# A fused kernel of two cross-attention and feed-forward layers: order of the first tile's work, position of the halo unit, and products of ones on TensorE

## The chip, the cores and the metric

The kernel runs on the eight cores of one Trainium2 chip. Every core runs the same program on its own 256 of the 2048 rows of x. The metric is the device time of the slowest core, in microseconds (us); lower is better. Each core has TensorE (PE), VectorE (DVE), ScalarE (ACT), GpSimd (POOL), SyncE (SP) and DMA queues. Each engine runs its own instructions in order and waits on semaphores.

## The reference

Each part adds to x (2048 x 256, float32):

```
x = x + depool(rmsnorm(layernorm(x)) @ W_in.T + b_in, rmsnorm(ctx)[:, :256], patch_lens)
x = x + bitlinear(layernorm(gelu(bitlinear(layernorm(layernorm(x)), w1, b1))), w2, b2)
x = x + attention(keys, values = halves of ctx (1601 x 512), query = layernorm(x), mask, 8 heads of 32)
x = x + bit_linear(silu(depthwise_conv(bit_linear(layernorm(x), w1), 3 taps)), w2)

bitlinear(x, w) = round(x * 127 / max|x| of its row) * dequant  @  clip(round(w / mean|w|), -1, 1) * mean|w|
```

The hidden width is 1024. The four weights are quantized on the chip, each over its whole matrix, so the mean of |w| is needed first. The convolution runs along the rows, so each core also needs the row before and the row after its own.

## The kernel before

**Tiles.** A core holds three row tiles: t = 0 and 1 with 128 rows each, and the halo (t = 2, `HALO`) with the two neighbour rows. All eight heads' keys that the mask leaves alive are in the last 400 keys; the branch `LIVE_TAIL` (4 pieces of 100 keys) is the one that runs with these inputs.

**Order.** Every engine's program is written out by hand. Semaphores with counted increments join them (`sem["q2"]`, `sem["rstd"]` and so on); a wait holds everything behind it on its engine. There is no planner. A PSUM bank is shared by several steps, so some waits only guard a bank.

**Stages.** 1. Up to 40 us: patch lengths, gather of context rows, first layer's depooling, layernorms, rounding to `q1`. 2. The first feed-forward: `q1T` (turned by TensorE, copied by ScalarE), the up products (L1270), `hidden(t)` on VectorE (L832), `gelu(t)` and `centered(t)` on ScalarE, `negative_mean`, `gained`, `variance2`, the power -0.5 on GpSimd (`rsqrt`, L371), `normed` (L853), `scaled2` (row maximum, scale), `rounded2` on ScalarE (L557), `quantized2` (L871), `turned2` (8 transposes on TensorE, L1280, copied by ScalarE, L562), `down(t)` (L1290), `second(t)` (L877). Weights are handled between: `weight_abs` on ScalarE, `weight_sum` on TensorE, `weight_scale` on VectorE (L752), `weight_round` on ScalarE or GpSimd (L389), `weight_clip` on VectorE (L761, L763). 3. Queries: `row_norm`, `rsqrt`, `queries` (L895), `query_parts` (three bf16 parts of a float32 query, turned by TensorE, L1297 and L1301, copied by ScalarE as `QA` and by VectorE as `QB`). Keys are handled the same way by `keys_turned` in six groups. 4. Attention: 17 units, 8 heads of tile 0, 8 of tile 1, and one for the halo at position `HALO_AT`. For unit u TensorE makes scores (L1373, L1375), VectorE masks them and takes the minimum (L1073), ScalarE takes exp (L600), TensorE turns the result (L1391), ScalarE copies it (L609), TensorE weighs the values (L1410). On TensorE one pass of the loop holds scores(u), the turning of u - 2 and the weighing of u - 3. Other work is laid between the units: the lists `between` and `late` give the unit before which each piece stands, one list per engine. 5. The tail: `weighted`, `third`, `last_rows`, `last_turned` (L1435, L1439), the up products of the last layer (L1458), `undone` and `taps` (the convolution, L1090 to L1102), silu, `rows_back` (L1451), row maximum and scale, `q5` (L1132), 16 transposes (L1466), 16 products (L1471), the result (L1136), two stores.

**GpSimd's queue** around the change: the second weight's rounding, the low key parts, the mask row, `X1b`, the powers of tiles 0, 1 and halo (semaphore `rstd` 6, 7, 8), the halo's three operations of layernorm (L413, L415, L417), the power of tile 0's queries (`rstd` 9), `weight_round(2)`, the halo's rounding, the power of tile 1's queries (10), `weight_round(3)`, the power of the halo's queries (11).

## Time and profile before

| | |
|---|---|
| three runs, median (lowest to highest) | 154.69 us (151.71 to 155.4) |
| the profiled execution | 151.92 us, span 150.2 us on core 5 |
| spans of cores 0 to 7 | 148.0, 145.4, 150.0, 149.5, 149.8, 150.2, 146.1, 149.5 us |
| mean granted clock of cores 0 to 7 | 0.81, 0.81, 0.75, 0.75, 0.77, 0.77, 0.79, 0.75 |
| busy, core 5 | PE 95.7, PEld 58.4, DVE 96.5, ACT 75.4, POOL 44.8 us |
| the chain that ended last | PE 39%, DVE 29%, DMA 12%, POOL 8%, issue 7%, ACT 4% |

PE is TensorE's matmul part and PEld its weight load, which overlaps it. The granted clock is the share of TensorE's full 2.4 GHz. In the rows, "out<-in" names what an instruction writes and reads, `arena` is a memory shared by many short-lived tiles, `banks` is PSUM, and `xN` is a count. A matmul's end is modelled, so its time holds some latency; the starts of successive ones tell the rate. "[idle before <-X]" is idle time of the engine and what ended it.

### The profile page before, as it was taken

The page shows a single profiled execution, that of the slowest core. Times are in us where ns is not written, and L with a number is a line of the kernel's source. Part 1 is how long each engine was busy: PE and PEld are TensorE (multiplying, and loading weights), DVE is VectorE, ACT ScalarE, POOL GpSimd, SP SyncE. Part 2 cuts the span into 40 slices and gives each one's busy share as a digit, 9 for nine tenths or more (in the row PEclk, how much of TensorE's full clock was granted, in tenths as well). Part 3 has the DMA queues.
Part 4 walks back from the last instruction along what each step waited for, and adds up shares of the span by engine and source line. Part 5 has one row for each costly group of instructions (what it writes and reads, how often), then busy time and mean ns, then how long its engine had stood idle before and what let it go on. Part 6 is the DMA issues. An engine that isn't in the chain of part 4 may idle for free.

```text
span 150.2 us, 1878 instructions; the slowest of 8 cores (145.4 to 150.2 us)
## 1 busy us (share of the span) xinstructions
PE 95.7 (64%) x586; PEld 58.4 (39%) x586; DVE 96.5 (64%) x269; ACT 75.4 (50%) x140; POOL 44.8 (30%) x64
## 2 busy tenths in 40 slices
PE   0137669970691202666799999999999428535191
PEld 0124154530321102444255666656646226213170
DVE  0768425599699889558695236558561772999921
ACT  0033247279934997982255266545546204564550
POOL 6005914011299445955440000103100011661000
PEclk9999999999568555555555699999999855765559
DMA  2797634999992000000000000000000000000002
GB/s 81 192 309 66 63 129 85 285 387 243 253 342 90 0 0 0 0 0 7 0 0 0 0 7 0 0 0 0 4 0 0 0 0 0 0 2 0 0 11 79
DMA packets 7907, 9.89 MB, mean 66 GB/s; under 512 B 1828, under 2 KB 6852, under 8 KB 7892
## 3 DMA queue, kind: packets, MB, share of 16 engines
q1 hardware_dynamic: 5556, 8.14, 18.1%
q10 hardware_dynamic: 2144, 0.98, 5.0%
q0 software_dynamic: 192, 0.59, 1.1%
q8 instruction: 7, 0.11, 0.3%
q14 instruction: 8, 0.07, 0.1%
HBM read 9.44 MB, written 0.26 MB: 65 GB/s over the span
## 4 chain that ended last, share of the span: by engine, by line
PE 39%; DVE 29%; DMA 12%; POOL 8%; issue 7%; ACT 4%; DVEq 0%; PEldq 0%; POOLq 0%; ACTq 0%
PE banks L1410 12%; PE banks L1391 7%; DMA arena<-in_ctx,idx 5%; DMA Krow<-in_k 5%; PE banks L1375 4%; PE banks L1373 4%; DVE arena L832 3%; POOL rc L371 2%; DVE arena L1098 2%; PE banks L1471 2%; DMA lens_i<-in_lens 2%; POOL arena L417 2%; DVE W L761 2%; DVE arena L1090 2%; ACT arena L645 2%
## 5 line engine op out<-in xcount | busy, mean ns | idle before, releaser
L1410 PE MATMUL banks<-arena,V 100*32 100x128 f32 x128 | 18.7, 294 | 0.0
L609 ACT ACTIVATE arena<-banks 100x512 f32<-100x512 f32 (+1 forms) x17 | 9.7, 573 | 16.7 <-PE banks L1391 16.5
L1073 DVE CUSTOM_DVE_ANT_0 arena<-banks,masktail 128x400 f32<-128x400 f32 (+1 forms) x17 | 9.7, 569 | 12.7 <-PE banks L1375 12.5
L371 POOL TENSOR_TENSOR rc<-r,halfpow 128x1 f32<-128x1 f32 (+3 forms) x6 | 6.7, 1108 | 35.4 <-DVE r L1042 14.6
L1410 PEld LDWEIGHTS banks<-arena,V 100*32 100x32 f32 x128 | 13.6, 117 | 3.8 <-issue 3.3
L600 ACT ACTIVATE arena<-arena,mn 128x400 f32<-128x400 f32 (+1 forms) x17 | 10.6, 623 | 6.9 <-DVE mn L1073 6.9
L1391 PE MATMUL banks<-ident,arena 128*100 128x128 f32 (+1 forms) x68 | 12.2, 309 | 0.3 <-PE banks L1406 0.3
L1391 PEld LDWEIGHTS banks<-ident,arena 128*100 128x100 f32 (+1 forms) x68 | 7.6, 143 | 4.8 <-issue 2.7
L389 POOL TENSOR_SCALAR staged<-staged,wrec 128x2048 f32<-128x2048 f32 x3 | 5.9, 1971 | 9.0 <-DVE wrec L752 9.0
L371 POOL TENSOR_TENSOR rp<-r,halfpow 128x1 f32<-128x1 f32 (+1 forms) x3 | 1.6, 541 | 21.9 <-DVE r L887 21.9
L1373 PE MATMUL banks<-KA,QA 128*128 128x400 bf16 x16 | 6.5, 408 | 2.1 <-issue 1.1
L1280 PE MATMUL banks<-ident,q 128*128 128x128 bf16 (+1 forms) x24 | 2.4, 259 | 8.3 <-DVE q L871 8.3
L478 ACT ACTIVATE W<-staged 128x2048 bf16<-128x2048 f32 x4 | 7.6, 1894 | 0.0
L1451 PE MATMUL banks<-ident,arena 128*128 128x128 f32 x16 | 4.0, 398 | 4.8 <-ACT arena L642 4.8
L645 ACT ACTIVATE arena<-arena,convb,convw 128x256 f32<-128x256 f32 x8 | 4.7, 598 | 4.3 <-DVE arena L1090 4.1
L1375 PE MATMUL banks<-KB,QB 64*128 64x400 bf16 x16 | 6.5, 404 | 0.0
L489 ACT ACT_TABLE_LOAD x1 | 1.3, 1283 | 10.0 <-issue 10.0
L1290 PE MATMUL banks<-W,q2T 128*128 128x256 bf16 (+1 forms) x24 | 4.8, 366 | 2.4 <-ACT q2T L562 2.4
L374 POOL DMA_INDIRECT arena<-in_ctx,idx x3 | 3.1, 1028 | 10.2 <-DVE idx L723 9.6
L1199 PE MATMUL banks<-arena 128*128 128x256 f32 (+1 forms) x12 | 5.6, 642 | 0.8 <-ACT arena L509 0.8
L545 ACT ACTIVATE arena<-arena 128x512 f32<-128x512 f32 (+1 forms) x6 | 3.7, 624 | 4.5 <-DVE arena L832 4.5
L1280 PEld LDWEIGHTS banks<-ident,q 128*128 128x128 bf16 (+1 forms) x24 | 1.8, 123 | 9.1 <-DVE q L871 9.0
(231 smaller groups left out, 249.7 us busy)
## 6 DMA issues: line engine op xcount, KB each, us to landing
staged<-in_w SPq DMA_DIRECT2D x4, 1024.0 KB, 11.6
row_h<-in_b SPq DMA_DIRECT2D x1, 512.0 KB, 9.7
row_h<-in_ln_g SPq DMA_DIRECT2D x1, 512.0 KB, 8.9
row_h<-in_ln_b SPq DMA_DIRECT2D x1, 512.0 KB, 10.7
Krow<-in_k SPq DMA_DIRECT2D x1, 400.0 KB
V<-in_v SPq DMA_DIRECT2D x1, 400.0 KB
KTtail<-in_kT SPq DMA_DIRECT2D x1, 400.0 KB, 14.4
X<-in_x SPq DMA_DIRECT2D x1, 384.0 KB, 5.3
```

What stands on the lines that cost most here:

```text
L371: g.tensor_tensor(out, var, halfpow[0:out.shape[0], 0:out.shape[1]], ALU.pow).then_inc(sem["rstd"], 1)
L389: g.tensor_scalar(Wst[i], Wst[i], wrec[:, i:i + 1], ROUND, ALU.mult, ALU.add).then_inc(sem["wround_last"], 1)
L478: A.activation(W16[i][:, :], Wst[i][:, :], ACT.Abs, accum_out=asum[:, i:i + 1]).then_inc(sem["wabs"], 1)
L600: A.activation(Ex[0:n, u % 2, :], Sc[0:n, u % 2, :], ACT.Exp, bias=mn[0:n, u:u + 1], scale=-1.0, accum_out=esum[0:n, u:u + 1]).then_inc(se ...
L609: A.activation(ET[0:kw, i % 2, 0:b - a, 0:n], bank(4 + i % 2)[0:kw, 0:(b - a) * P].rearrange("p (a n) -> p a n", n=P)[:, :, 0:n], ACT.Copy ...
L645: A.activation(cv0[:, c, :], hh[:, c, 1:1 + ROWS], ACT.Identity, bias=convb[:, c:c + 1], scale=convw[:, c, 1:2]).then_inc(sem["cv0"], 1)
L1073: V_.tensor_tensor_reduce(Sc[0:n, u % 2, a * kw:b * kw], bank(i % 2)[0:n, 0:(b - a) * kw], mask[0:n, a * kw:b * kw], 1.0, 3.0e38, ALU.add, ...
L1199: M(psX[t][0:n, :], zT0[:, k, cols[t]], WinT[:, k, :], start=k == 0, stop=False)
L1373: M(o, QA[:, t, h, :], KA[:, h, :], start=True, stop=False)
L1375: last = M(o, QB[r, t, h // 2, :], KB[r, h // 2, :], start=False, stop=True)
L1391: last = TR(bank(4 + i % 2)[0:kw, (j - a) * P:(j - a) * P + n], Ex[0:n, u % 2, j * kw:(j + 1) * kw], ident[0:n, 0:n])
L1410: last = M(o, v[:, h * DH:(h + 1) * DH], ET[0:kw, i % 2, j - a, :], start=first, stop=final)
```

## The change

What it does, engine by engine:

- ScalarE turns the three `q1T` copies into one. The first up products wait for this copy; the wait for the second weight's scale moves to the halo's up products.
- VectorE: `hidden(1)` stands right behind `hidden(0)`; the second weight's clip is cut into two halves for its first pass, laid between later steps. Tile 0 alone goes through `scaled2`, `quantized2`, `second`, `row_norm`, `queries` and `query_parts`. Tile 1's and the halo's later pieces stand between the attention units.
- ScalarE: the same for `rounded2(1)`, `turned2(1)`, and the key copies are laid between.
- GpSimd: the powers' order and their semaphore counts change; the halo's three operations come behind the power of tile 0's queries.
- TensorE: `turned2(1)` and `down(1)` move into attention, before units 3 and 4, `query_parts(1)` into unit 7. `keep_busy(count, i)` issues that many bf16 products of a 128x128 tile of ones with itself into bank i, read by nobody: 110 before attention, 24 in it, 121 behind it.
- The halo's unit moves from position 13 to 15, and banks are given out anew.

```
-HALO_AT = 13
+HALO_AT = 15
...
-        K_BANKS = (3, 4, 2, 0, 1, 7)
+        K_BANKS = (3, 4, 2, 0, 1, 4)
-        WSUM_BANK = (0, 0, 6)
+        Q2_BANK = (6, 6, 3)
+        WSUM_BANK = (0, 7, 3)
+        RSTD2, RSTD3 = (6, 7, 9), (8, 10, 11)
...
             g.tensor_tensor(Klow, heads(Krest[0:KW, :, :]), Kmiddle, ALU.subtract).then_inc(sem["Kl"], 1)
+            pool.wait_ge(ld["ld_rowh"], 48)
+            rsqrt(RSTD2[0], rc2[:, 0:1], r2[:, 0:1])
             pool.wait_ge(ld["ld_mrow"], 16)
...
                 g.tensor_tensor(X1b[0:n, t, :], X1[0:n, t, :], b2[0:n, :], ALU.add).then_inc(sem["X1b"], 1)
-            for t in range(TILES):
-                rsqrt(6 + t, rc2[:, t:t + 1], r2[:, t:t + 1])
-            rsqrt(8, rc2[0:2, HALO:NT], r2[0:2, HALO:NT])
-            pool.wait_ge(sem["rstd"], 8)
+            rsqrt(RSTD2[1], rc2[:, 1:2], r2[:, 1:2])
+            rsqrt(RSTD3[0], rp3[:, 0:1], r3[:, 0:1])
+            rsqrt(RSTD2[HALO], rc2[0:2, HALO:NT], r2[0:2, HALO:NT])
+            pool.wait_ge(sem["rstd"], RSTD2[HALO])
             pool.wait_ge(sem["t2"], 1)
-            pool.wait_ge(ld["ld_rowh"], 48)
             wh = w2[0:2, HALO % 2, :]
             g.tensor_tensor(wh, wh, ln2_b[0:2, :], ALU.add).then_inc(sem["w2h"], 1)
-            rsqrt(9, rp3[:, 0:1], r3[:, 0:1])
             weight_round(2)
+            rsqrt(RSTD3[1], rp3[:, 1:2], r3[:, 1:2])
             g.tensor_scalar(t2[0:2, HALO % 2, :], w2[0:2, HALO % 2, :], sc2[0:2, HALO:NT], ROUND, ALU.mult, ALU.add).then_inc(sem["t2"], 1)
-            rsqrt(10, rp3[:, 1:2], r3[:, 1:2])
+            rsqrt(RSTD3[HALO], rp3[0:2, HALO:NT], r3[0:2, HALO:NT])
             weight_round(3)
-            rsqrt(11, rp3[0:2, HALO:NT], r3[0:2, HALO:NT])
...
-            q1T_bank = (5, 6, 7)
-            for t in range(NT):
-                n = N_OF[t]
-                act.wait_ge(sem["q1T_ps"], t + 1)
-                A.activation(q1T[:, :, t * P:t * P + n], bank16(q1T_bank[t])[:, 0:DK * n].rearrange("p (k n) -> p k n", k=DK), ACT.Copy).then_inc(sem["q1T"], 1)
+            act.wait_ge(sem["q1T_ps"], NT)
+            A.activation(q1T[:, :, :], bank16(5)[:, 0:DK * COLS].rearrange("p (k n) -> p k n", k=DK), ACT.Copy).then_inc(sem["q1T"], 1)
...
                 act.wait_ge(sem["q2T_ps"], t + 1)
-                A.activation(q2T[:, t, :, 0:n], bank16(6)[:, 0:HK * n].rearrange("p (k n) -> p k n", k=HK), ACT.Copy).then_inc(sem["q2T"], 1)
+                A.activation(q2T[:, t, :, 0:n], bank16(Q2_BANK[t])[:, 0:HK * n].rearrange("p (k n) -> p k n", k=HK), ACT.Copy).then_inc(sem["q2T"], 1)
             gelu(0)
+            keys_turned(2)
+            centered(0)
             gelu(1)
-            centered(0)
-            keys_turned(2)
+            weight_abs(2)
+            keys_turned(3)
+            rounded2(0)
+            centered(1)
+            keys_turned(4)
+            turned2(0)
             gelu(2)
             A.activation(warm[:, :], halfpow[:, 0:1], ACT.Exp).then_inc(sem["a_step"], 1)
-            centered(1)
+            keys_turned(5)
+            weight_abs(3)
             centered(2)
-            rounded2(0)
-            weight_abs(2)
-            turned2(0)
-            rounded2(1)
-            weight_abs(3)
-            turned2(1)
-            for g in range(3, KGROUPS):
-                keys_turned(g)
             queries_turned(0)
...
-                between = [(5, lambda: queries_turned(1)), (8, lambda: turned2(HALO))]
+                between = [(0, lambda: rounded2(1)), (3, lambda: turned2(1)), (7, lambda: queries_turned(1)), (11, lambda: turned2(HALO))]
...
                 settled()
-                dve.wait_ge(sem["rstd"], 6 + t)
+                dve.wait_ge(sem["rstd"], RSTD2[t])
                 step(V_.scalar_tensor_tensor(w2[:, t, :], u2[:, t, :], rc2[:, t:t + 1], ln2_b, ALU.mult, ALU.add))
-            def scaled2(t):
+            def largest2(t):
                 n = N_OF[t]
                 step(V_.tensor_reduce(am2[0:n, t:t + 1], w2[0:n, t % 2, :], AX.X, ALU.max, apply_absolute_value=True))
+            def scaled2(t):
+                n = N_OF[t]
+                if t != 1:
+                    largest2(t)
                 settled()
...
                 n = N_OF[t]
-                dve.wait_ge(sem["rstd"], 9 + t)
+                dve.wait_ge(sem["rstd"], RSTD3[t])
                 step(V_.tensor_scalar(rq3[0:n, t:t + 1], rp3[0:n, t:t + 1], -float(DH) ** -0.5, None, ALU.mult))
...
             hidden(0)
-            weight_clip(1)
             hidden(1)
             gained(0)
+            variance2(0)
+            weight_clip_half(1, 0)
+            negative_mean(1)
+            normed(0)
+            marks["w2"] = steps[0]
+            scaled2(0)
+            weight_clip_half(1, 1)
+            quantized2(0)
+            weight_clip_low(1)
+            gained(1)
             hidden(2)
-            negative_mean(1)
-            variance2(0)
-            normed(0)
-            negative_mean(2)
-            scaled2(0)
             variance2(1)
-            gained(1)
             normed(1)
-            variance2(HALO)
-            quantized2(0)
-            scaled2(1)
-            quantized2(1)
             second(0)
             row_norm(0, X2, "X2", 1, bn3, mv3, r3)
+            largest2(1)
+            negative_mean(2)
             queries(0)
             query_parts(0)
-            weight_scale(2, 2)
-            settled()
-            dve.wait_ge(ld["ld_c2"], 16)
-            step(V_.tensor_scalar(wq4e[0:2, :], wq[0:2, 2:3], tab["edge"][0:2, :], None, ALU.mult))
+            scaled2(1)
             queries_turned(0)
-            scaled2(HALO)
+            def edge_weight():
+                settled()
+                dve.wait_ge(ld["ld_c2"], 16)
+                step(V_.tensor_scalar(wq4e[0:2, :], wq[0:2, 2:3], tab["edge"][0:2, :], None, ALU.mult))
...
-                between = [(1, lambda: second(1)), (1, lambda: row_norm(1, X2, "X2", 2, bn3, mv3, r3)), (2, lambda: queries(1)), (3, lambda: query_parts(1)),
-                           (4, lambda: quantized2(HALO)), (6, lambda: queries_turned(1)), (10, lambda: second(HALO)), (10, lambda: row_norm(HALO, X2, "X2", 3, bn3, mv3, r3)),
-                           (8, lambda: weight_clip(2)), (14, lambda: weight_clip(3)), (11, lambda: queries(HALO)), (12, halo_queries)]
-                late = [(11, lambda: weighted(0)), (12, lambda: inverted(0)), (13, lambda: third(0)), (13, lambda: row_norm(0, X3, "X3", 1, bn4, mv4, r4))]
+                between = [(1, lambda: quantized2(1)), (2, lambda: weight_scale(2, 2)), (2, edge_weight), (3, lambda: variance2(HALO)),
+                           (4, lambda: second(1)), (4, lambda: row_norm(1, X2, "X2", 2, bn3, mv3, r3)), (5, lambda: queries(1)), (6, lambda: query_parts(1)),
+                           (8, lambda: queries_turned(1)), (9, lambda: scaled2(HALO)), (10, lambda: weight_clip(2)), (11, lambda: quantized2(HALO)),
+                           (12, lambda: second(HALO)), (12, lambda: row_norm(HALO, X2, "X2", 3, bn3, mv3, r3)), (13, lambda: queries(HALO)), (14, halo_queries),
+                           (16, lambda: weight_clip(3))]
+                late = [(11, lambda: weighted(0)), (12, lambda: inverted(0)), (14, lambda: third(0)), (15, lambda: row_norm(0, X3, "X3", 1, bn4, mv4, r4))]
                 dve.wait_ge(sem["maskneg"], 1)
...
+            def keep_busy(count, i):
+                for _ in range(count):
+                    M(bank(i)[:, 0:P], ones16[:, :], ones16[:, :], start=True, stop=True)
             pe.wait_ge(sem["set0"], STRI)
...
             def keys_turned(g):
-                if g >= 3:
-                    pe.wait_ge(sem["hp"], {3: 1, 4: 2, 5: 5}[g])
+                if g == KGROUPS - 1:
+                    pe.wait_ge(sem["Kab_v"], 1)
+                elif g >= 3:
+                    pe.wait_ge(sem["hp"], {3: 1, 4: 2}[g])
                 o = bank16(K_BANKS[g])
...
-            q1T_bank = (5, 6, 7)
             for t in range(NT):
                 for k in range(DK):
-                    last = TR(bank16(q1T_bank[t])[:, k * n:(k + 1) * n], q1[0:n, t, k * P:(k + 1) * P], ident16[0:n, 0:n])
+                    last = TR(bank16(5)[:, k * COLS + t * P:k * COLS + t * P + n], q1[0:n, t, k * P:(k + 1) * P], ident16[0:n, 0:n])
                 last.then_inc(sem["q1T_ps"], 1)
...
                 n = N_OF[t]
-                pe.wait_ge(sem["q1T"], (1, 2, 3)[t])
+                pe.wait_ge(sem["q1T"], 1)
                 if t == 0:
                     pe.wait_ge(sem["X1"], NT)
+                elif t == HALO:
                     pe.wait_ge(sem["wrec"], 2)
-                elif t == HALO:
                     pe.wait_ge(sem["Kab"], 1)
...
                 n = N_OF[t]
+                if t == HALO:
+                    pe.wait_ge(sem["QB"], TILES)
                 pe.wait_ge(sem["q2"], t + 1)
                 for k in range(HK):
-                    last = TR(bank16(6)[:, k * n:(k + 1) * n], q2[0:n, t % 2, k * P:(k + 1) * P], ident16[0:n, 0:n])
+                    last = TR(bank16(Q2_BANK[t])[:, k * n:(k + 1) * n], q2[0:n, t % 2, k * P:(k + 1) * P], ident16[0:n, 0:n])
                 last.then_inc(sem["q2T_ps"], 1)
                 n = N_OF[t]
-                if t == HALO:
+                if t == 1:
+                    pe.wait_ge(sem["wrec"], 4)
+                elif t == HALO:
                     pe.wait_ge(sem["QA"], TILES)
...
                 M(bank(3)[0:2, D:2 * D], tab["selq"][0:2 * HEADS, :], atth[0:2 * HEADS, :], start=True, stop=True).then_inc(sem["halo_ps"], 1)
+            pe.wait_ge(sem["hp"], 4)
+            keep_busy(14, 5)
+            pe.wait_ge(sem["v_step"], marks["w2"])
+            keep_busy(16, 5)
+            pe.wait_ge(sem["sc2"], 1)
+            keep_busy(12, 5)
+            pe.wait_ge(sem["t2"], 1)
+            keep_busy(9, 5)
             turned2(0)
-            pe.wait_ge(sem["hp"], 2 * NT)
+            keep_busy(11, 5)
             pe.wait_ge(sem["Kab"], 2)
             down(0)
-            turned2(1)
-            down(1)
+            keep_busy(8, 5)
+            pe.wait_ge(sem["X2"], 1)
+            keep_busy(9, 5)
+            pe.wait_ge(sem["rstd"], RSTD3[0])
+            keep_busy(9, 5)
+            pe.wait_ge(sem["zq"], 1)
+            keep_busy(13, 5)
+            pe.wait_ge(sem["Kab"], KGROUPS - 1)
+            query_parts(0)
+            keep_busy(9, 6)
+            pe.wait_ge(sem["hp"], 2 * NT)
             weight_sum(2, 2)
-            pe.wait_ge(sem["Kab_v"], 1)
-            query_parts(0)
-            pe.wait_ge(sem["Kab"], KGROUPS - 1)
             pe.wait_ge(ld["ld_v"], 16)
...
-                between = [(2, lambda: pe.wait_ge(sem["wrec"], 4)),
-                           (5, lambda: query_parts(1)), (7, lambda: turned2(HALO)), (10, lambda: down(HALO)), (12, halo_queries)]
+                between = [(3, lambda: turned2(1)), (4, lambda: down(1)), (7.5, lambda: query_parts(1)), (11, lambda: turned2(HALO)),
+                           (12, lambda: down(HALO)), (14, halo_queries)]
                 late = [(12, lambda: weighted_rows(0)), (19, halo_rows)]
...
                             piece()
+                    if u == HEADS:
+                        keep_busy(8, 6)
                     if u < len(us):
                         scores(u)
+                    if u == 1 or u == 2:
+                        keep_busy(8, 6)
                     if ng == 1 and 0 <= u - 2 < len(us):
                         turn_and_weigh(u - 2)
+                    for at_u, piece in between:
+                        if at_u == u + 0.5:
+                            piece()
                     if 0 <= u - 3 < len(us):
...
                     last_turned(i, t)
+                    if i == 0:
+                        keep_busy(28, 7)
+                        pe.wait_ge(sem["rstd"], 13)
+                        keep_busy(30, 7)
+                keep_busy(10, 7)
                 pe.wait_ge(sem["q4T"], NT)
...
                     rows_back(c)
+                    if c == 1:
+                        keep_busy(14, 5)
+                    elif c == 3:
+                        keep_busy(10, 5)
+                    elif c == 5:
+                        pe.wait_ge(sem["hh"], HK - 1)
+                        keep_busy(3, 2)
+                keep_busy(14, 2)
+                pe.wait_ge(sem["sc5"], 1)
+                keep_busy(8, 2)
+                pe.wait_ge(sem["t5"], 1)
+                keep_busy(4, 2)
                 for i in range(2 * TILES):
                     for k in range(HK // 2):
```

## Rows read from the trace of the kernel before

**Rows 1.** Spans of the cores: us from first to last instruction, mean granted clock.
```profile
core 0: 148.0 us, clock 0.812
...
core 5: 150.2 us, clock 0.772
```

**Rows 2.** Core 5, windows: us, busy of PE PEld DVE ACT POOL, granted clock, DMA.
```profile
47.50:70.00 22.50, 8.33 (x62) 6.04 (x62) 17.02 (x40) 19.04 (x29) 13.20 (x10) 0.50 0.00 1
...
70.00:85.00 15.00, 13.77 (x55) 7.33 (x55) 9.75 (x27) 5.15 (x14) 4.44 (x4) 0.50 0.00 0
...
85.00:119.00 34.00, 32.30 (x227) 20.67 (x225) 19.10 (x62) 18.56 (x44) 2.45 (x2) 1.00 0.00 1
...
133.00:146.50 13.50, 7.92 (x42) 5.91 (x43) 9.85 (x24) 6.72 (x11) 2.07 (x3) 0.50 0.01 4
```

**Rows 3.** Core 0: the score products of line 1373, and a window.
```profile
L1373 PE MATMUL banks<-KA,QA x16: 329/343/541, 71.5 to 107.1; 128*128 128x400 bf16 x16
...
78.75:85.00 6.25, 6.25 (x49) 4.18 (x48) 4.25 (x15) 4.59 (x11) 0.00 (x0) 0.99 0.00 0
```

**Rows 4.** The chain of waits, core 5: start us, us, what.
```profile
40.24 1.02 PE banks L1270 x2
...
42.89 2.53 DVE W L761
...
70.16 0.52 PE banks L1373
```

**Rows 5.** Instructions in order of time, core 5, before the first score.
```profile
46.26 1.39 DVE L832 SCALAR_TENSOR_TENSOR arena<-banks,dq,row_h 128x512 f32<-128x512 f32 x2
...
51.49 1.28 DVE L853 SCALAR_TENSOR_TENSOR arena<-arena,rc,row_h 128x1024 f32<-128x1024 f32 x1 [0.74 <-POOL rc L371]
...
55.37 1.22 ACT L557 ACTIVATE arena<-arena,roundcol,sc 128x1024 f32<-128x1024 f32 x1
...
58.52 1.03 PE L1280 MATMUL banks<-ident,q 128*128 128x128 bf16 x8 [7.68 <-DVE q L871]
...
60.76 1.86 PE L1290 MATMUL banks<-W,q2T 128*128 128x256 bf16 x8 [1.21 <-ACT q2T L562]
...
63.09 0.47 DVE L877 SCALAR_TENSOR_TENSOR XB<-banks,dq,X1b 128x256 f32<-128x256 f32 x1
```

**Rows 6.** The chain of waits in attention, core 5.
```profile
78.69 0.45 PE banks L1373
...
82.44 0.97 PE banks L1297 x8
...
90.93 0.28 PE banks L1373
...
93.04 0.28 PE banks L1373
...
115.62 0.52 PE banks L1322 x2
```

**Rows 7.** The chain of waits on GpSimd before the first score.
```profile
58.99 1.19 POOL arena L413
...
62.69 2.67 POOL arena L417
...
65.36 0.52 POOL rp L371
```

**Rows 8.** Instructions in order of time: queries and GpSimd's weight rounding.
```profile
66.09 0.41 DVE L895 TENSOR_SCALAR arena<-XB,mv,rq 128x256 f32<-128x256 f32 x1
...
74.86 1.97 POOL L389 TENSOR_SCALAR staged<-staged,wrec 128x2048 f32<-128x2048 f32 x1
...
75.10 1.88 DVE L895 TENSOR_SCALAR arena<-XB,mv,rq 128x256 f32<-128x256 f32 x1
```

**Rows 9.** Instructions in order of time, the end of the tail.
```profile
141.93 1.89 PE L1466 MATMUL banks<-ident,arena 128*128 128x128 bf16 x16 [3.02 <-DVE arena L1132]
...
143.61 3.34 PE L1471 MATMUL banks<-W,arena 128*128 128x256 bf16 x16
```

12 lines of the change are left out of this document (10 added, 2 removed).

## The prediction, made before the changed kernel had run

> **What bounds the kernel now.** I read the cores' spans first, then the windows, then the chain of waits, then the instructions in order of time around the places that the diff touches. No engine is full over the span; the chain changes its owner by stage. Core 5, the slowest, spans 150.2 us, and core 0 two less, although core 0 gives its first score later [rows 1]. The windows tell why [rows 2]: from 47.5 to 85 us TensorE has the lower of its two clock levels (0.50, 1.2 GHz), from 85 to 119 the higher (1.00, 2.4 GHz), and it is low again in nearly all of the tail. Core 0's 16 products L1373 (one per unit of a tile) run from 71.5 to 107.1, and its level is high from 78.75 on [rows 3]; core 5's begin at 70.16.
>
> Up to the first score (70.16) the chain goes through VectorE, ScalarE and GpSimd, TensorE mostly waits [rows 4, 5]. In attention (70.2 to 117.3, 47.1 us) TensorE is the bound: it is busy 32.30 us of 34 in the long window [rows 2]. One unit takes 82.44 - 78.69 = 3.75 us at the low level and 93.04 - 90.93 = 2.11 us at the high one [rows 6], so a microsecond spent low gives back 1 - 2.11/3.75 = 0.44. In the tail VectorE's convolution holds the chain, and TensorE again at its end [rows 9].
>
> **The change, part 1: up to the first score.** Three copies of the turned queries become one, and the first products no longer wait for the second weight's scale: they start about 0.4 us ahead of 40.24 [rows 4]. The large step is that the clipping of the second weight (2.53 us on VectorE [rows 4]) and its idle time no longer stand before hidden(1): it starts straight behind hidden(0), near 42.5 instead of 46.26 [rows 5]. Half of the clip is then laid into VectorE's wait for GpSimd's power. normed(0) comes at about 47.1 instead of 51.49, and ScalarE's rounding at 50.1 instead of 55.37, later than it could, since weight_abs(2) and a copy of keys are now queued ahead of it. down(0) comes near 54.8 instead of 60.76: 6.0 us gained [rows 5]. VectorE then gives some back: gained(1), hidden(2), variance2(1) and normed(1) now stand ahead of second(0). At 1.28 + 1.39 + 0.14 + 1.28 us and 0.5 for the power between [rows 5, 7], all taken from the same operations of tile 0 and the old places, second(0) starts at about 58.6 instead of 63.09, so 4.5 us are left. Behind it, the halo's three GpSimd operations (58.99 to 62.69 + 2.67 us [rows 7]) no longer stand in front of the power of tile 0; the gain of about 1 us is used up by largest2(1) (1.2 us) on VectorE, which hides the power. The turned query parts (8 transposes took 0.97 us low [rows 6]) save some 0.5 at the high level. Before first scores I keep **-5.2**: 70.16 becomes 65.0. The moved DMAs are none, and the weights had landed long before.
>
> **Part 2: attention.** Terms against the 47.1 us of core 5.
> - Clock: TensorE's work between 70.16 and 85 is the 15.0 us less about 1.4 of waits, 13.5; times 2.11/3.75 it is 7.6: **-5.9**.
> - turned2(1) and down(1) move in. They took 1.03 and 1.86 us low [rows 5]; at 0.56 that is **+1.6**.
> - 24 products of ones. No row shows them. The nearest are the 8 bf16 transposes of 128x128 in 1.03 us [rows 5]: 0.12 each at the low level, 0.07 at the high one by the ratio of the units. **+1.7** as an upper value; where TensorE waits anyway, 0.
> - down(1) at unit 4 waits for ScalarE's copy of the turned q2, queued behind an exp and a copy: **+0.9**.
> - With a quick TensorE the first three units are bound by the round over VectorE and ScalarE: **+1.1** (0 to 2).
> - **GpSimd's queue.** variance2(HALO) now comes at unit 3, and behind its power are queued the three halo operations (6.4 us from 58.99 to 65.36 [rows 7]) and weight_round(2) (1.97 [rows 8]); only then comes the power of tile 1. From unit 3 that is 0.9 + 6.4 + 2.0 + 0.6 = 9.9 us, while VectorE reaches queries(1), which waits for it, two units later, after some 6.4. VectorE stops for 3.5 us with scores of unit 5 behind it; TensorE has work for about half of that: **+1.8** (0 to 3.5).
> - HALO_AT 15: halo_rows at position 19 stands right behind weigh(15) now, and weigh(16) is queued behind it. Before, three units lay between, and TensorE ran 115.62 without a wait [rows 6]. Now it waits for a reciprocal, a 0.43 product and the semaphores: **+1.2**.
>
> Sum -5.9 + 1.6 + 1.7 + 0.9 + 1.1 + 1.8 + 1.2 = **+2.4**. The clock is regained, and the work moved in and three new waits take it. That the level is high when attention begins I take as likely, not as given: between 47.5 and 65 the level was low in each stretch where TensorE mostly waited [rows 2], and the 110 products fill only a part of those waits. But if it falls, the products take 0.12 us each, and 13 of them, 12 transposes and 9 more (4.1 us) stand without a gap right before the first score.
>
> **Part 3: the tail.** The last 16 transposes and 16 products take 143.61 + 3.34 - 141.93 = 5.0 us low [rows 9]; the high level takes away 2.5, of which ScalarE's four copies keep 0.5: -2.0. The turning of the last rows, the first of the up products and the last rows_back save 0.8, 0.3 and 0.5. The 121 products of ones must fit into waits: the 28 + 30 around the power of tile 1 take 4.1 us high, in a gap of 4.5 us (118.5 to 123), so they just fit; low they take 7.0, 2.5 too many. I charge 0.3. **-3.3**.
>
> **Sum:** 151.92 - 5.2 + 2.4 - 3.3 = **145.8** against the profiled execution's own time (span 150.2 and 1.7 around it). The lowest of the shown runs (151.71) agrees with it, the median (154.69) is 2.8 above; I put a third of that on top: **146.7**.
>
> **A rule against the change.** On core 5 queries(1) took 1.88 us where queries(0) took 0.41, and it ended with the weight_round that ran beside it (74.86 + 1.97 = 76.83, against 76.98) [rows 8]: one engine kept the other out. The Trainium skill, "SBUF — State Buffer", on the engine side's ports, says that VectorE and GpSimd share one pair as an exclusive lock for the whole instruction, and the trace agrees with 1.88 against 0.41 us. The change lays 6.4 us of GpSimd's two-input operations beside attention's VectorE work, so the new wait above can grow.
>
> **The rivals.**
> - *Neither late power nor slow start* (0.16): the two terms 1.8 and 1.1 fall away, because GpSimd's operations end sooner beside an idle VectorE: **142.9**.
> - *GpSimd and VectorE keep each other out* (0.08): three 0.65 us score reductions and a 1.3 us rounding are added to the queue in front of tile 1's power, about +2.9: **148.7**.
> - *The high level is lost in one place* (0.14): attention starts low for 7 to 8 us, as core 0 did [rows 3]: 8 x 0.44 = 3.5, less some wait that it hides; or it is lost in the convolution, where TensorE waits much, and the 2.5 us at the end stay. About **149**. In both places (0.07): **152**. For it speaks that the level was low wherever TensorE waited [rows 2].
> - *Slower* (0.09): attention begins low and rises only with the dense block of 12 transposes, as on core 5, where the high level began at 85, after the block at 82.44 [rows 2, 6]. That block moved from unit 5 to unit 7.5. TensorE's work until there is 7.5 x 3.75 + 2.9 + 24 x 0.12 = 34 us low instead of 19 high, +14.5; the waits of 2.7 hide behind it. 145.8 + 11.8 = **157.6**. It decides once attention is low for more than (6.1 + 3.0)/0.44 = 21 us. Against it: core 0 rose earlier [rows 3], and 34 dense operations stand before the first score.
> - *Forecast*: 0.46.
>
> **How the numbers follow.** A measurement of this kernel can tell about 2% from no change: below 148.9 is faster on the scale of 151.9, above 155.0 slower. Faster: 0.46 + 0.16, and half of the 148.7 and 149 cases, 0.12: 0.74. Slower: the last rival and a little of the case at 152, 0.09. Same: the rest, 0.17. The range reaches from under the best rival (142.9, less a TensorE that fills no gap with products) to the case at 152: 141.5 to 152.5; only the slow rival and edges are outside.
>
> **What would show it.** The granted clock at 60 to 65 us and from the first score on, on all cores; first L1373 product at 65 (core 5 of before 70.2); the start of down(0) 6 us ahead; VectorE waiting for GpSimd's rp in unit 5 (3 to 4 us), with weight_round ahead of it; TensorE waiting for the halo's product just before the last weigh; the last products at 0.11 instead of 0.21 us each. The forecast falls if attention is longer than 51 us with a high clock, if the granted level falls between 119 and 137, or if the first score comes after 67.

## The result, and the profile after

The changed kernel took **145.91 us** (median of four runs, 145.56 to 147.23) beside 154.12 us for the kernel before in the same session: ratio **0.957**, 95% interval 0.946 to 0.969. Forecast were 146.7 us in a range of 141.5 to 152.5, and faster with 0.74. Some executions run in a slower state, in which the cores of one die are longer at a lower granted clock: the medians below are over all executions, the ratios and their intervals leave such ones out, and the traces of e5 and e6 are of executions that count as such.

Spans and granted clock of three cores, from the list by core:

```profile
core 0: 143.2 us, clock 0.914
...
core 4: 145.4 us, clock 0.894
core 5: 141.6 us, clock 0.892
```

The granted clock was 0.75 to 0.81 before. The slowest core is now core 4; its windows (engine columns as in [rows 2]):

```profile
47.50:67.25 19.75, 11.55 (x125) 10.21 (x126) 15.04 (x32) 15.24 (x25) 6.44 (x8) 0.83 0.13 48
...
70.00:85.00 15.00, 13.65 (x112) 9.42 (x109) 7.45 (x28) 8.29 (x20) 8.88 (x6) 1.00 0.00 1
85.00:114.00 29.00, 26.57 (x185) 16.65 (x182) 19.70 (x55) 14.99 (x35) 4.16 (x4) 1.00 0.00 1
114.00:119.50 5.50, 5.02 (x56) 4.96 (x57) 4.05 (x17) 0.60 (x2) 0.70 (x1) 0.69 0.00 0
...
132.00:138.75 6.75, 6.23 (x44) 5.16 (x45) 6.37 (x18) 2.75 (x5) 0.38 (x1) 0.50 0.00 0
```

Attention, 67.36 to 114.0 us, runs at the high level from end to end, and so it does on the other seven cores. The tail does not: here it is low for most of 114 to 118 and from 132 to 138.75, and each of the other cores has a low stretch between 122 and 137 us too.

One core of one execution hides too much, so I cut each core's span at the same four points: first up product, first score product, VectorE's copy of the last tile's weighed values (the end of attention), last output value (the starts of these instructions). Means over the eight cores of the profiled execution, in us; the experiments stand in the same table:

| kernel | to up products | to first score | attention | tail | store | span | median time | ratio to before |
|---|---|---|---|---|---|---|---|---|
| before | 40.19 | 29.86 | 45.62 | 29.48 | 3.41 | 148.56 | | |
| changed | 39.84 | 24.68 | 46.64 | 27.34 | 3.97 | 142.46 | 145.91 | 0.957 |
| e1_no_products | 40.06 | 24.36 | 46.99 | 29.71 | 3.35 | 144.47 | 148.53 | 0.976 |
| e2_none_before_attention | 39.86 | 24.23 | 47.78 | 27.40 | 3.71 | 142.97 | 146.64 | 0.963 |
| e6_none_in_attention | 39.65 | 24.15 | 48.84 | 27.31 | 3.59 | 143.54 | 150.70 | 0.989 |
| e2b_none_in_tail | 39.54 | 24.64 | 46.67 | 29.53 | 3.56 | 143.94 | 148.42 | 0.970 |
| e4_old_order_with_products | 39.96 | 29.59 | 43.26 | 27.35 | 3.73 | 143.89 | 147.97 | 0.967 |
| e3_power_first | 39.56 | 24.46 | 50.04 | 27.36 | 3.96 | 145.39 | 150.64 | 0.989 |
| e5_halo_14 | 39.64 | 25.34 | 47.30 | 27.35 | 3.91 | 143.54 | 147.76 | 0.959 |
| e7_power_first_halo_14 | 39.52 | 24.19 | 55.53 | 27.33 | 3.57 | 150.14 | 154.89 | 1.021 |
| e8_power_before_rounding | 38.94 | 24.56 | 46.15 | 27.42 | 3.91 | 140.99 | 144.24 | 0.947 |
| e9_fewer_in_tail | 39.38 | 24.16 | 46.66 | 27.71 | 3.66 | 141.57 | 146.37 | |
| e10_power_first_40_products | 39.02 | 24.61 | 49.26 | 27.39 | 3.76 | 144.05 | 147.72 | 0.969 |
| e11_rounding_after_parts | 39.04 | 24.17 | 45.88 | 27.42 | 3.98 | 140.49 | 143.79 | 0.941 |

Where a kernel's clock was the same on all its cores, attention agreed between them within 0.2 us, so this column tells tenths; the ratios' intervals are about 0.01 wide to each side (0.03 for e2b), so most of the changed kernel's variants overlap with it there, and what parts them is read from the stages.

The change therefore brought 5.2 us up to the first score and 2.1 in the tail, and lost 1.0 in attention and 0.6 at the store.

**Up to the first score.** Core 5 in order of time:

```profile
41.77 1.53 DVE L841 SCALAR_TENSOR_TENSOR arena<-banks,dq,row_h 128x512 f32<-128x512 f32 x2 [0.17 <-PE banks L1295]
...
46.09 1.48 DVE L862 SCALAR_TENSOR_TENSOR arena<-arena,rc,row_h 128x1024 f32<-128x1024 f32 x1
...
49.25 1.24 ACT L558 ACTIVATE arena<-arena,roundcol,sc 128x1024 f32<-128x1024 f32 x1 [0.71 <-DVE sc L676]
...
53.74 1.03 PE L1321 MATMUL banks<-W,q2T 128*128 128x256 bf16 x8 [0.33 <-ACT q2T L563]
...
56.45 0.48 DVE L891 SCALAR_TENSOR_TENSOR XB<-banks,dq,X1b 128x256 f32<-128x256 f32 x1
...
63.44 0.33 PE L1420 MATMUL banks<-KA,QA 128*128 128x400 bf16 x1
```

These are the rows that answer to [rows 5]: hidden(1), normed(0), rounding, down(0), second(0), and the first score of [rows 3, 4]. They stand 4.5, 5.4, 6.1, 7.0, 6.6 and 6.7 us ahead of core 5 before, whose first up product in turn was 1.3 us later (40.24 against 38.94).

Core 4 gave its first score at 67.36. Two waits for transfers explain it; core 0 has the second of them too (1.76 us), the other six cores have neither:

```profile
43.05 2.73 DVE L841 SCALAR_TENSOR_TENSOR arena<-banks,dq,row_h 128x512 f32<-128x512 f32 x4 [3.06 <-DMA row_h<-in_ln_b]
...
50.64 1.91 ACT L482 ACTIVATE W<-staged 128x2048 bf16<-128x2048 f32 x1 [2.25 <-DMA staged<-in_w]
```

A row of layernorm and a weight landed late for the work that now wants them. The stage took 27.2 us there and 23.6 to 25.3 elsewhere; it is the slowest core for that reason alone. In the kernel before, no core waits for a transfer in this stage, and it takes 29.6 to 29.9 us on all eight. The second wait comes with the new order: `weight_abs(2)` (L482) stood behind tile 0's rounding and ran at 55.78 us on core 4; now it stands ahead of it and has to wait for the weight until 50.64. Both waits return on some cores in the traces of e2b, e3, e5 and e8, up to 4.3 us long.

**The late power in attention**, core 4, GpSimd, VectorE and TensorE:

```profile
71.08 0.54 POOL L377 TENSOR_TENSOR rc<-r,halfpow 2x1 f32<-2x1 f32 x1 [8.64 <-DVE r L857]
...
73.65 1.03 PE L1321 MATMUL banks<-W,q2T 128*128 128x256 bf16 x8 [0.70 <-ACT q2T L563]
...
75.43 2.34 POOL L423 TENSOR_TENSOR arena<-arena,row_h 2x1024 f32<-2x1024 f32 x1
...
76.04 0.57 DVE L1091 CUSTOM_DVE_ANT_0 arena<-banks,masktail 128x400 f32<-128x400 f32 x1
...
77.76 1.96 POOL L395 TENSOR_SCALAR staged<-staged,wrec 128x2048 f32<-128x2048 f32 x1
79.70 0.54 POOL L377 TENSOR_TENSOR rp<-r,halfpow 128x1 f32<-128x1 f32 x1
80.27 0.15 DVE L907 TENSOR_SCALAR rq<-rp 128x1 f32<-128x1 f32 x1 [3.65 <-POOL rp L377]
80.46 0.41 DVE L909 TENSOR_SCALAR arena<-XB,mv,rq 128x256 f32<-128x256 f32 x1
...
81.42 0.34 PE L1420 MATMUL banks<-KA,QA 128*128 128x400 bf16 x1 [0.51 <-DVE mn L1091]
...
85.94 0.33 PE L1420 MATMUL banks<-KA,QA 128*128 128x400 bf16 x1 [0.79 <-ACT QA L567]
...
112.29 0.59 PE L1353 MATMUL banks<-arena,c 16*2 16x256 f32 x2 [0.84 <-DVE arena L982]
```

VectorE stops 3.65 us for the power, as forecast, but TensorE loses only 0.51 us to it. With q2T (0.70), QA (0.79), the halo's product (0.84) and a stop of 0.7 for tile 1's rounded rows these are the main stops of the stage.

### The profile page after: what moved, and what is told of

The parts are those of the page before. It is cut to its first block, busy times and chain, and to the rows that moved or that the text cites. A ratio compares the mean times of both kernels' runs of the same rounds, so it can differ in the third digit from the quotient of the medians.

```text
span 145.4 us, 2384 instructions; the slowest of 8 cores (140.9 to 145.4 us)
## 1 busy us (share of the span) xinstructions
PE 101.7 (70%) x840; PEld 70.5 (48%) x841; DVE 94.1 (65%) x270; ACT 74.8 (51%) x138; POOL 41.3 (28%) x64
## 4 chain that ended last, share of the span: by engine, by line
PE 26%; DVE 20%; DMA 18%; issue 12%; SPq 8%; POOL 7%; ACT 5%; DVEq 0%; PEldq 0%; ACTq 0%; POOLq 0%
DMA staged<-in_w 12%; PE banks L1165 6%; PE banks L1457 5%; DMA arena<-in_ctx,idx 5%; SPq L343 3%; PE banks L1438 3%; SPq L340 2%; DVE arena L1116 2%; SPq L342 2%; DVE arena L1091 2%; DVE arena L1108 2%; ACT arena L645 2%; POOL arena L421 2%; DMA lens_i<-in_lens 1%; POOL staged L395 1%
## 5 line engine op out<-in xcount | busy, mean ns | idle before, releaser
L1165 PE MATMUL banks<-ones 128*128 128x128 bf16 x255 | 23.0, 257 | 8.4 <-DVE arena L862 3.3
L1165 PEld LDWEIGHTS banks<-ones 128*128 128x128 bf16 x255 | 19.9, 119 | 10.7 <-DVE arena L862 3.5
L1457 PE MATMUL banks<-arena,V 100*32 100x128 f32 x128 | 17.0, 276 | 0.0
L377 POOL TENSOR_TENSOR rc<-r,halfpow 128x1 f32<-128x1 f32 (+3 forms) x6 | 4.2, 708 | 41.1 <-DVE r L857 17.4
L1457 PEld LDWEIGHTS banks<-arena,V 100*32 100x32 f32 x128 | 12.7, 109 | 2.9 <-issue 2.8
L1091 DVE CUSTOM_DVE_ANT_0 arena<-banks,masktail 128x400 f32<-128x400 f32 (+1 forms) x17 | 9.5, 565 | 5.4 <-PE banks L1422 4.7
L1438 PE MATMUL banks<-ident,arena 128*100 128x128 f32 (+1 forms) x68 | 10.6, 278 | 0.1
L482 ACT ACTIVATE W<-staged 128x2048 bf16<-128x2048 f32 x4 | 7.6, 1899 | 2.2 <-DMA staged<-in_w 2.2
L1438 PEld LDWEIGHTS banks<-ident,arena 128*100 128x100 f32 (+1 forms) x68 | 6.6, 127 | 3.6 <-ACT arena L600 1.9
L1420 PE MATMUL banks<-KA,QA 128*128 128x400 bf16 x16 | 5.4, 338 | 1.3 <-ACT QA L567 0.8
L841 DVE SCALAR_TENSOR_TENSOR arena<-banks,dq,row_h 128x512 f32<-128x512 f32 (+1 forms) x6 | 4.1, 739 | 3.1 <-DMA row_h<-in_ln_b 3.1
L1422 PE MATMUL banks<-KB,QB 64*128 64x400 bf16 x16 | 5.4, 340 | 0.0
```

The lines of the kernel that those rows point to most:

```text
L482: A.activation(W16[i][:, :], Wst[i][:, :], ACT.Abs, accum_out=asum[:, i:i + 1]).then_inc(sem["wabs"], 1)
L1091: V_.tensor_tensor_reduce(Sc[0:n, u % 2, a * kw:b * kw], bank(i % 2)[0:n, 0:(b - a) * kw], mask[0:n, a * kw:b * kw], 1.0, 3.0e38, ALU.add, ...
L1165: M(bank(i)[:, 0:P], ones16[:, :], ones16[:, :], start=True, stop=True)
L1420: M(o, QA[:, t, h, :], KA[:, h, :], start=True, stop=False)
L1422: last = M(o, QB[r, t, h // 2, :], KB[r, h // 2, :], start=False, stop=True)
L1438: last = TR(bank(4 + i % 2)[0:kw, (j - a) * P:(j - a) * P + n], Ex[0:n, u % 2, j * kw:(j + 1) * kw], ident[0:n, 0:n])
```

## The experiments

Each edit starts from the changed kernel unless it is said otherwise; attention and the other stages are those of the table.

**What the products do, and what the order does.** First without any product:

```
 def keep_busy(count, i):
-    for _ in range(count):
-        M(bank(i)[:, 0:P], ones16[:, :], ones16[:, :], start=True, stop=True)
+    return
```

> The changed kernel with all 255 products of ones taken out; every wait, the new order and the halo at 15 stay. Theory A (the order brings the first score forward, the products bring the clock): the first score comes at 63.5 to 68 us as in the changed kernel, but the granted level is low (0.50) when attention begins and for 8 us or more of it, and low again from its end; attention (first score to the copy of the last tile's weighed values) takes 50 to 54 us instead of 46.6; the time is 149 to 153 us. Theory B (the products do nothing, the denser order holds the clock by itself): the mean granted clock stays near 0.90 and the time at 145 to 147. Theory C (the order does nothing, all comes from the clock): the first score comes near 70 and the time at 153 or more.

The ratio was 0.976 (0.963 to 0.989), the median 148.53 us. Windows of core 5, whose first score comes at 65.65:

```profile
64.00:68.00 4.00, 3.63 (x18) 1.82 (x15) 1.92 (x7) 2.76 (x4) 0.00 (x0) 0.50 0.02 4
68.00:73.00 5.00, 5.00 (x24) 3.33 (x24) 2.10 (x11) 2.92 (x9) 3.07 (x3) 0.50 0.01 2
74.00:110.00 36.00, 34.57 (x248) 22.50 (x245) 24.24 (x70) 19.25 (x46) 8.96 (x7) 1.00 0.00 1
```

Attention starts low, and the level rises at about 73 us with no product at all; on the eight cores that is 4.4 to 7.6 us behind the first score. The stage takes 47.0 us on every core, only 0.35 more than with the products, and not the 50 to 54 that I gave to theory A. The order alone brings the 5.5 us up to the first score, as that theory had it. The products' part in the whole is the tail's 2.4 us and these 0.35, less 0.6 at the store. Then the products of one stretch at a time:

```
-    keep_busy(...)      (the ten calls between "hp" >= 4 and the first score)
+    pass
```

> The changed kernel without the 110 products that stand ahead of attention; the 24 in it and the 121 behind it stay. Theory A: the level is low from about 50 us to some 5 to 10 us into attention, which gets 2 to 4 us longer than 46.6; the first score is at most 0.6 us later (12 transposes at the low level); time 147.5 to 150. Theory B (the products in attention's first units and its own work bring the clock up at once): within 0.7 us of the changed kernel, 145.2 to 146.6.

Ratio 0.963 (0.953 to 0.973). Up to the first score nothing is lost without them; in attention 1.1 us, which is less than the 2 to 4 of theory A and more than theory B allows. It is also 0.8 us more than with no product at all (e1): both start low, but here the 16 products of units 1 and 2 stand in that low stretch. The same cut in the tail:

> The changed kernel without the 121 products behind attention. Theory A as I predicted it: the tail (copy of the last tile's values to the end of the span, 31.4 us on core 4) gets 2 to 3.5 us longer, as the last 16 transposes and 16 products run at the low level (5.0 us instead of 3.4); time 147.5 to 149.5. Rival: the products of the tail cost by standing in the way (0.35 us where the 58 ran low) nearly what they bring; time 145.3 to 147.

Ratio 0.970 (0.941 to 0.999). The tail is 2.2 us longer, as expected and on every core (29.2 us or more, against 27.5 or less): that is where the products pay. And in attention alone:

> The changed kernel without the 24 products in attention (units 1, 2 and 8); the others stay. If they cost what I charged (1.7 us; 24 x 0.057 = 1.4 by the profile after), attention falls to 45.0 to 45.4 us with the level still high. If they lie in waits, it stays at 46.4 to 46.7. Rival: they hold the level, and without them it falls to 0.50 in the first units: 47.5 to 50.

The median was 150.70 us, ratio 0.989 (0.983 to 0.995). The mean of the cores' attention is 1.85 us longer than without any product; the ratio too is worse than 0.976, though the two intervals overlap. Cores 0, 2 and 5 kept 46.6 us, core 6 47.0, core 3 47.8, and cores 1, 4 and 7 took 52.0. The same window of core 1 and, below it, of core 2:

```profile
82.75:96.00 13.25, 12.62 (x58) 7.20 (x59) 6.71 (x16) 4.61 (x13) 1.11 (x1) 0.57 0.01 2
```

```profile
82.75:96.00 13.25, 12.58 (x96) 8.44 (x93) 10.31 (x24) 6.67 (x17) 3.60 (x3) 1.00 0.00 1
```

Up to there both issue the same instructions in the same times; at unit 8 TensorE then waits 1.3 us for QA with nothing before the wait, and on three cores its level falls some 1.5 us later, for 13.6 us: 58 matmuls instead of 96. So the level was lost, as the rival had it, but at unit 8 and not in the first units. It is no accident of this execution: in all twelve, cores of 144 us or less with a granted clock of 0.88 or more stand beside cores of 145 us or more with 0.88 or less, each time other ones and on both dies. Cores 0, 2 and 5 show the price of the 24 products at the high level: nothing (46.6 with and without).

Attention with and without the two groups of products: none 47.0 us, only the 24 in it 47.8, only the 110 ahead of it 48.8, both 46.6. Either group alone makes it longer, and both together gain 0.35. For this stage the products are worth little to this order, and one group without the other is worse than none.

Then the other half, the kernel before with products at the corresponding waits:

```
 (kernel before)
+    keep_busy(14, 5) ... keep_busy(16, 5) ... keep_busy(12, 5) ...
     turned2(0) ... down(0)
     turned2(1)
     down(1)
+    keep_busy(...) at X2, rstd, zq, behind query_parts(0), units 1 and 2, and in the tail as in the changed kernel
```

> The kernel before, in its old order and with the halo at 13, with 247 products of ones put into the corresponding waits: 110 ahead of attention, 16 in units 1 and 2, 121 behind it. Theory A: the first score stays near 70; attention begins high and takes about 43 us instead of 47 (13.5 us of its work at 0.56); the tail saves 1.5; time 146.5 to 149.5. Theory C (all comes from the clock): 144.5 to 146.5, as the changed kernel. Rival (the old order's waits are too long for these counts, the level falls all the same): 151 to 154.

Ratio 0.967 (0.954 to 0.979), as theory A had it. It starts attention as late as before (29.59) and runs it in 43.26 us, at the high level but for 3.4 us on core 0. So the clock is worth 2.4 us in attention to the old order, and at the same clock the new order costs 3.4 there: it is shorter by 4.9 before attention, of which it keeps 1.5. The two halves of the change do not add: by the mean span the products alone (e4) bring 4.7 us, the order alone (e1) 4.1, both 6.1.

**The late power.** What if tile 1's power stands ahead of the halo's three operations?

```
     rsqrt(RSTD2[HALO], rc2[0:2, HALO:NT], r2[0:2, HALO:NT])
+    rsqrt(RSTD3[1], rp3[:, 1:2], r3[:, 1:2])
     ...
     weight_round(2)
-    rsqrt(RSTD3[1], rp3[:, 1:2], r3[:, 1:2])
```

> The changed kernel with GpSimd's queue put otherwise: the power for tile 1's queries stands ahead of the halo's three operations and the weight's rounding, nothing else changes. If the late power is a wait on the path as I forecast (1.8 us), VectorE's 3.6 us wait ahead of queries(1) goes below 0.7 and attention, 46.6 us on every core of the changed kernel, falls to 44.6 to 45.2. Rival: TensorE has work queued for most of that wait (the profile shows it idle only 0.5 us ahead of the next scores, and 0.8 ahead of the first of tile 1), so attention falls by 0.3 to 1.3, to 45.3 to 46.3.

The opposite of a gain: attention 50.04 us, kernel 150.64 us. Core 2, VectorE, GpSimd and TensorE in order of time:

```profile
73.77 0.56 DVE L1091 CUSTOM_DVE_ANT_0 arena<-banks,masktail 128x400 f32<-128x400 f32 x1
73.78 2.34 POOL L422 TENSOR_TENSOR arena<-arena,row_h 2x1024 f32<-2x1024 f32 x1
...
74.26 2.16 DVE L917 CAST QPa<-arena 128x512 bf16<-128x512 f32 x1
76.20 2.41 POOL L424 TENSOR_TENSOR arena<-arena,row_h 2x1024 f32<-2x1024 f32 x1
76.45 2.45 DVE L919 TENSOR_TENSOR qrest<-arena,QPa 128x256 f32<-128x256 f32 x1
78.60 2.13 POOL L395 TENSOR_SCALAR staged<-staged,wrec 128x2048 f32<-128x2048 f32 x1
78.93 2.08 DVE L921 CAST QPa<-qrest 128x512 bf16<-128x512 f32 x1
...
81.07 1.03 PE L1328 MATMUL banks<-ident,QPa 128*128 128x128 bf16 x8 [3.22 <-DVE QPa L921]
```

L917, L919 and L921 take 0.42 to 0.43 us each where GpSimd is idle, and here 2.16, 2.45 and 2.08; each ends 0.3 us behind the GpSimd instruction that ran beside it. That is the 1.88 us of [rows 8] three times over. The Trainium skill, "SBUF — State Buffer", section "SBUF: two separate sides", states that GpSimd and VectorE operations of certain forms, those with two inputs in SBUF among them, take a shared port pair as an exclusive lock for the whole instruction. The trace agrees with 2.45 us for 0.42 at L919, which has two such inputs. The scores' reduction L1091, one of whose inputs is in PSUM, takes its usual 0.56 us beside the same GpSimd work. Here it started first; but in the changed kernel it starts 0.6 us into a GpSimd operation on every core and still takes 0.57 (core 4 above, 76.04). Nor does every operation on SBUF alone wait: the small aggregate of the layernorm (L899) takes 0.18 us beside the same GpSimd operations as elsewhere.

TensorE waits 3.22 us, and its level falls behind the wait (3.5 us on core 2, 7 on cores 1, 3 and 7). To part the two costs, 40 products went into that wait:

```
     for at_u, piece in between:
         if at_u == u + 0.5:
+            keep_busy(40, 6)
             piece()
```

> The earlier experiment with the power taken first (attention 50.0 us, 3.4 more than the changed kernel), with 40 products of ones put into TensorE's wait of 3.2 us for tile 1's first query parts, ahead of these transposes. It parts the two costs of that run: VectorE's operations locked out by GpSimd's, and the low clock of 3.5 us that came behind TensorE's wait. The 40 products take 2.3 us at the high level (0.057 each), inside the wait. If the lock is the main cost, VectorE delivers as late as before, TensorE still resumes there at the same time, and only the work done at the low level (about 3.3 us of it, half of which comes back) is saved: attention 48.4 us, 47.8 to 49.0. If the fallen level was the whole cost: 46.6 to 47.2. If neither, because TensorE's level falls all the same: 50.0.

Core 2, TensorE, and a window:

```profile
77.48 2.40 PE L1165 MATMUL banks<-ones 128*128 128x128 bf16 x40
80.87 0.62 PE L1328 MATMUL banks<-ident,QPa 128*128 128x128 bf16 x8 [0.99 <-DVE QPa L921]
```

```profile
82.00:90.00 8.00, 7.21 (x55) 4.84 (x53) 5.68 (x14) 5.43 (x13) 1.10 (x1) 1.00 0.00 1
```

The level stays high and attention is 49.26 us, 0.3 above the range that I gave to the lock as the main cost. Of the 3.4 us that the power's early place costs, 2.6 stay when the level holds, and I put them down to the lock; 0.8 are the level.

If the lock is the cause, the halo's work must keep its place beside an idle VectorE, and the power may pass only the rounding:

```
+    rsqrt(RSTD3[1], rp3[:, 1:2], r3[:, 1:2])
     weight_round(2)
-    rsqrt(RSTD3[1], rp3[:, 1:2], r3[:, 1:2])
```

> The changed kernel, with one GpSimd step swapped: the power of tile 1's queries is taken after the halo's three normalising operations and before the 2 us rounding of the third weight, instead of behind it. If GpSimd and VectorE lock each other out, which is what the run with the power first pointed to, this gives nothing: the power comes 2.0 us earlier, VectorE starts its normalised queries 2.0 us earlier, and the second of its two operations then takes 1.9 us instead of 0.41 beside the rounding, so that the first cast of tile 1's queries starts within 0.4 us of where it stood. Attention (first score to the copy of the last tile's weighed values, mean over the cores) 46.6 us, 46.3 to 47.0; the kernel 146, within 1% of the changed one. The rival, that only the halo's operations lock VectorE out, and the rounding does not: the casts start 1.5 to 2.0 us earlier, attention falls to 45.6 or less where TensorE waited for them. A third, that any VectorE work beside GpSimd costs more than it saves: attention 48 or more.

```profile
75.48 1.96 POOL L395 TENSOR_SCALAR staged<-staged,wrec 128x2048 f32<-128x2048 f32 x1
75.70 1.89 DVE L909 TENSOR_SCALAR arena<-XB,mv,rq 128x256 f32<-128x256 f32 x1
```

(Core 2.) As expected the subtraction takes 1.89 us instead of 0.41 and eats most of the 2.0 us; 0.5 is left, which takes TensorE's wait of 0.51 us away. Attention is 46.15 us on the mean, 46.1 to 46.3 on every core, slightly better than the 46.3 to 47.0 that I gave. The ratio is 0.947 (0.934 to 0.959).

Last, the rounding goes where VectorE is idle, and the parts one unit earlier:

```
     rsqrt(RSTD3[1], rp3[:, 1:2], r3[:, 1:2])
+    pool.wait_ge(sem["QB"], TILES)
     weight_round(2)
 TensorE:  (7.5, query_parts(1)) -> (6.5, ...);  VectorE: (8, queries_turned(1)) -> (7, ...);  ScalarE: (7, queries_turned(1)) -> (6, ...)
```

> On top of the run with the power before the rounding (attention 46.15 us on the mean of the cores): GpSimd's rounding of the third weight now waits until VectorE has copied tile 1's turned query parts, where VectorE was idle for 2.2 us, and these parts are made one unit earlier (6.5 instead of 7.5). If the lock between GpSimd and VectorE is the only thing that held the queries back, VectorE's 1.89 us subtraction is 0.41 again, the casts start 1.5 us earlier, and the rounding keeps nobody out. TensorE, which was the bound and waited for QA only 0.8 us, gives back at most that: the wait for QA goes, up to 0.8 us for QPa comes in at the earlier place. Attention 45.8 us, 45.3 to 46.2; kernel 144. The rival, that TensorE gains the whole 1.5 us: 44.7. The third, that the earlier place makes TensorE wait longer for QPa than it saved for QA, and its level falls behind the wait: 47 or more.

```profile
72.76 0.41 DVE L910 TENSOR_SCALAR arena<-XB,mv,rq 128x256 f32<-128x256 f32 x1
...
74.97 0.62 PE L1329 MATMUL banks<-ident,QPa 128*128 128x128 bf16 x8 [0.80 <-DVE QPa L922]
...
76.47 1.97 POOL L395 TENSOR_SCALAR staged<-staged,wrec 128x2048 f32<-128x2048 f32 x1 [3.94 <-DVE QB L930]
```

(Core 2.) All three things happen: 0.41 us again, the wait for QA gone, one of 0.80 us for QPa in its stead. Attention 45.88 us. This kernel has the lowest median, **143.79 us, ratio 0.941** (0.929 to 0.952), though the interval overlaps with the changed kernel's; attention takes 45.8 to 46.0 us on the eight cores, against 46.6 to 46.7. The rest of its lead in the median lies in the first stages, which these edits do not touch, and is not claimed.

**The halo's place.** HALO_AT 15 back to 14:

> The changed kernel with the halo's unit at 14 instead of 15. As forecast, TensorE's wait for the halo's product (0.8 us in the profile, forecast 1.2) goes, and attention falls from 46.6 to 45.6 to 46.0 us. Rival: the halo's queries are not ready for unit 14 and the wait only moves there: 46.4 to 47.5.

The wait for the halo's product went, and core 2 shows another in its place:

```profile
PE banks L1416 <- DVE QH L937: 0.6, 1, 0.6
```

Attention was 47.30 us against 46.64, on every core and at the high level, so the rival held: position 15 costs 0.84 us at its end and is still the better one in attention. The kernel's ratio, 0.959 (0.948 to 0.970), does not part the two. This edit, the power first and no products in attention together:

> The changed kernel with all three edits: power of tile 1 first, halo at 14, no products in attention. If the three gains add up: attention 44.0 to 45.2 us and the time 1.3 to 2.5 us below the changed kernel's 145.9, 143.4 to 144.6. Rival: one wait hides another, or the level falls: 145.3 or more.

This is slower than the kernel before: 154.89 us, ratio 1.021 (1.010 to 1.032), and attention takes 55.5 us instead of 44.0 to 45.2. Core 2:

```profile
83.00:100.00 17.00, 16.42 (x74) 9.40 (x72) 8.10 (x22) 6.56 (x16) 1.10 (x1) 0.50 0.01 1
```

TensorE is busy and low for 17 us (the low stretch is 20.5 us long); seven of eight cores show it, and only core 6 (49.7 us of attention) rises early. It is the price of my slower rival, reached another way.

**The burst in the tail.**

```
     keep_busy(28, 7)
     pe.wait_ge(sem["rstd"], 13)
-    keep_busy(30, 7)
+    keep_busy(14, 7)
```

> The changed kernel with 14 instead of 30 products after the last tile's power at the start of the tail (42 instead of 58 in that gap). On cores that enter the tail at TensorE's low level, where 58 products took 4.8 to 4.9 us and the first real product of the gap's end started 0.35 to 0.45 us after its input, that delay goes; on cores at the high level the products left end some 1 us before the input. If the products need not fill the gap to its end, the tail (copy of the last tile's weighed values to the last output value, mean over the cores) is 27.34 less 0.1 to 0.2, 27.1 to 27.3. If the level falls because the last 16 are missing, the tail is longer by what the 12 up products and what follows lose: 28.0 or more, up to 29.5 as with no products at all in the tail. Attention unchanged at 46.6.

The median was 146.37 us beside 152.04 of before; there is no interval for it. Six cores have a tail of 27.4 to 27.5 us as before the edit, cores 3 and 4 one of 28.4. The first 12 up products on core 4 and, below it, on core 2:

```profile
119.54 2.44 PE L1517 MATMUL banks<-q4T,W 128*128 128x258 bf16 x12
```

```profile
117.20 1.74 PE L1517 MATMUL banks<-q4T,W 128*128 128x258 bf16 x12
```

On core 4 they fell into a low stretch. Neither branch of the expectation holds for all cores; with 58 products no core lost this, and their known harm is small (core 4 below).

## Why the prediction came out, and which terms did not

The total was 0.8 us off, and the sign was right. Several terms were mis-sized, and the errors partly cancel: attention came out 2.9 us better than its term, the tail 1.2 and the store 0.6 worse, and the slowest core lost some 3 us to transfers that no term had. That the total lies so near is in part luck.

**Up to the first score, -5.2: measured -5.5** from the start of the measured span (70.05 to 64.52 on the mean). hidden(1), normed(0), the rounding and down(0) stand 2.8, 7.1, 10.3 and 14.8 us behind the first up product on core 5; forecast were 2.7, 7.3, 10.3 and 15.0. The missed term is second(0): 17.5 instead of 18.8. I charged gained(1), hidden(2), variance2(1), a power and normed(1) behind down(0), but the first two had been done while VectorE waited for it. Half of that was given back: from second(0) to the first score it took 7.0 us, not 6.4.

**Attention, +2.4 against core 5's 47.1: measured 46.6, -0.5** (on the mean of the cores +1.0, since three cores of the kernel before rose early and took only 43.7 to 43.9).
- *Clock, -5.9, and slow start, +1.1: too much together.* The old order with products ran in 43.2 us on core 5, so the clock is worth 3.9 there and not 4.8; the slow start takes 2.0 of the 5.9. The kernel before shows the split by itself. Its cores 0, 1 and 6 begin attention with 7.2 to 7.7 low microseconds and take 43.7 to 43.9 us, only some 0.5 more than with none. The other five have 12.7 to 15.3 and take 46.1 to 47.3, so each further low microsecond costs some 0.45, near the 0.44 of the prediction. The run without products (e1) agrees: 4.4 to 7.6 low microseconds cost 0.35 on every core alike.
- *The new order, +1.6 +0.9 +1.2 +1.8: 5.5 forecast, 3.4 measured.* The rows: q2T 0.70 for 0.9, the halo's product 0.84 for 1.2, and the late power **0.51 for 1.8**; the work moved in takes the forecast 1.6 (0.6 and 1.03). VectorE's stop was 3.65 for 3.5 us, so the mechanism is the forecast one, but TensorE had nearly enough prepared work to cover it. Two waits that I had not named came in, 0.79 us for QA at unit 8 and 0.7 for tile 1's rounded rows. Together the rows make more than 3.4, as the old order had stops of its own, which I did not price.
- *24 products, +1.7: nothing.* At the high level 28 took 1.73 us in the tail (e9, core 5), 0.06 each, and in attention they lie in waits (e6, cores 0, 2 and 5). Where attention starts low they do cost: 0.8 us (e2 against e1).
- The level was high on all cores at the first score, as I took for likely. The 110 products in front of it are worth 1.1 us beside the 24, and without the 24 they are worth less than nothing (e6 against e1). Without the 110 (e2, e1) attention starts low and the level rises by itself after 4.4 to 7.6 us.

**Tail, -3.3: measured -2.1.** The end came nearly as forecast:

```profile
115.32 4.80 PE L1165 MATMUL banks<-ones 128*128 128x128 bf16 x58
...
119.59 0.19 DVE L680 TENSOR_SCALAR dq<-am,wq 128x1 f32<-128x1 f32 x1
...
120.05 0.60 PE L1489 MATMUL banks<-ident,dq 2*128 2x1 f32 x4
...
138.10 1.52 PE L1537 MATMUL banks<-ident,arena 128*128 128x128 bf16 x16
139.46 2.02 PE L1542 MATMUL banks<-W,arena 128*128 128x256 bf16 x16
```

The last 16 + 16 take 3.4 us on core 4 where [rows 9] have 5.0, so -1.6 for -2.0. The other -1.6 for three places was mis-sized: about 0.5 is there. That VectorE's convolution hid the rest is likely, since the prediction itself has it holding the chain there, but no run shows it. On this core, low at the start of the tail, the 58 products take 4.80 us and end 0.3 us after dq; I charged 0.3. So "they just fit" was right in size, and only on the low cores does it cost.

**Store: nothing forecast, +0.6.** The last stage went from 3.41 to 3.97 us. The kernels without products in the tail have 3.35 and 3.56, those with them 3.57 to 3.98; the cores scatter by more than that, and the cause stays open.

**The slowest core.** 145.8 against 151.92 was the sum for one profiled execution. That execution of the changed kernel took 147.23 us, the highest of its four, because of core 4's late transfers (some 3 us that no term had). The other cores stand at 140.9 to 143.5. The prediction's "the weights had landed long before" was the wrong step here: the change moves ScalarE's reading of the third weight forward, on core 5 from 56.5 to 45.83, and on core 4 the weight landed 2.25 us too late for it; the row of layernorm, 3.06 us late, had no term either.

**The rivals.** "Neither late power nor slow start" did not come about: VectorE did wait 3.65 us, though that cost only 0.5, and the slow start cost more than its 1.1. "They keep each other out" did not decide: GpSimd's queue took 8.6 us from the halo's power to that of tile 1 (71.08 to 79.70) where [rows 7, 8] give 0.5 + 6.4 + 2.0, so it was not stretched: VectorE stood still for 3.65 us of it, and L1091 and the other operations beside it took their usual times. The price of that rival is real as soon as operations that keep each other out do overlap (e3, 2.6 us). "The level is lost" appeared in parts of the tail (core 4, 132 to 138.75), and the slower rival's low attention appeared in e6 and e7, behind a wait at units 7.5 to 8 and not at the start.

**The signs.** Two of the signs named against the forecast were there. The level fell between 119 and 137 us, and on all eight cores; it may be part of what the tail lacks, though the last products still ran high. And core 4 gave its first score after 67, for the transfers. The forecast time held in spite of them, which belongs to the cancelling above.

## What to carry to other kernels

Cost a clock gain from cores or runs that differ in it, not from the ratio of two units alone: what was hidden behind slow TensorE work comes out, here 3.9 us for 5.9, and the first seven low microseconds of this stage were nearly free. Try products of ones stretch by stretch: here they paid in the tail, and for attention one group without the other did harm. When GpSimd and VectorE have work at the same time, look in the trace for operations that are stretched; a wait that keeps the two apart can be cheaper than an earlier start, and moving the GpSimd operation into VectorE's idle time (e11) gets both. When work moves forward, ask when its transfers land. And compare stages over all cores: a tenth of a microsecond is readable there when the kernel's time scatters by a per cent.

## What the runs showed of the hardware

- One GpSimd operation on 2 partitions of 1024 elements stretched a VectorE cast on 128 partitions from 0.42 to 2.16 us, and a two-input subtraction from 0.42 to 2.45; a reduction with one input in PSUM stayed at 0.57 us beside the same work, also where GpSimd had started first.
- The same program at the same point gives different levels on different cores: in e6, TensorE waits 1.3 us at unit 8 on all of them, and three fall to 1.2 GHz for 13.6 us, one for 3.4, and four not at all. On core 1 the low level held although TensorE was busy 12.62 of the 13.25 us from 82.75 on. A wait that costs 1.3 us can so cost 5.4 more.
- With no product of ones (e1) the level rose 4.4 to 7.6 us behind the first score. After its fall in attention it came back within 3.5 us on core 2 of e3, but only after some 20 us in e7, with TensorE busy 16.42 of 17.00 us on core 2. What decides between these the runs do not show.
